# Sums over tokens of keys times rows, as three products of rounded and left-over parts

## The edit

The row and key operands of the sums get a rounded copy in float32r (`xh`, `kh`, made by ScalarE) and the rest (`xl`, `kl`, subtracted by GpSimd). Each product becomes xh·kh + xh·kl + xl·kh. The first head's product moves behind the attention output, next to the second. The three new buffers share space with half of the expert weights, so those of experts 4 to 7 are loaded at step 33, after the last sum over tokens.

```diff
+        with ExitStack() as keys:
+            keys.enter_context(nc.sbuf_tensor("first_experts", [128, ELATE * 2 * F], F32))
+            kh = keys.enter_context(nc.sbuf_tensor("kh", [128, NCH, HEADS * NF], F32R))
+            kl = keys.enter_context(nc.sbuf_tensor("kl", [128, NCH, HEADS * NF], F32R))
+            xl = keys.enter_context(nc.sbuf_tensor("xl", [128, 2, NCH, D], F32R))
         wv_all = ctx.enter_context(nc.sbuf_tensor("wv_all", [128, E, 2, F], F32))
...
+        xh = sb("xh", [128, 2, NCH, D], F32R)
# sync
-                    for e in range(E):
-                        sp.dma_start(wv_all[:, e, 0], ffw[e]).then_inc(s("weights_in"), 16)
-                        sp.dma_start(wv_all[:, e, 1], ffv[e]).then_inc(s("weights_in"), 16)
+                    expert_weights(range(ELATE))
+                if n == NPAIR + 1:
+                    sp.wait_ge(s("g_done"), 2 * NPAIR)
+                    expert_weights(range(ELATE, E))
# tensor
-                if b:
-                    pe.wait_ge(s("x_ones"), mb + 1)
-                    pe.wait_ge(s("k_exp"), NCH * mb + 1)
-                    at_least(pe, s("m_evac"), 4 * mb)
-                    context_head(pb, 0)
                 if a:
                     pe.wait_ge(s("ln1_x"), n + 1)
                     transpose_tokens(lambda ch: xtok[:, pc, ch], s("xt_done"))
...
-                    pe.wait_ge(s("k_exp"), NCH * mb + NCH)
-                    context_head(pb, 1)
+                    pe.wait_ge(s("x_low"), mb + 1)
+                    at_least(pe, s("m_evac"), 4 * mb)
+                    for i in range(2):
+                        pe.wait_ge(s("k_low"), NCH * mb + i + 1)
+                        context_head(pb, i)
+                    pe.wait_ge(s("k_low"), NCH * mb + NCH)
                     context_tails(pb)
...
             def context_head(p, i):
-                pe.matmul(bank[(6, 1)[i]][:, :], xtok[:, p, i], kf[:, i], start=True, stop=False)
+                o_ = bank[(6, 1)[i]]
+                pe.matmul(o_[:, :], xh[:, p, i], kh[:, i], start=True, stop=False)
+                pe.matmul(o_[:, :], xh[:, p, i], kl[:, i], start=False, stop=False)
+                pe.matmul(o_[:, :], xl[:, p, i], kh[:, i], start=False, stop=False)
 
             def context_tails(p):
-                for i in range(2):
-                    r = slice(64 * i, 64 * i + TAIL)
-                    t = pe.matmul(bank[(6, 1)[i]][:, :], xtok[r, p, 2], kf[r, 2], start=False, stop=True)
-                    t.then_inc(s("g_done"), 1)
+                for x_, k_, last in ((xh, kh, False), (xh, kl, False), (xl, kh, True)):
+                    for i in range(2):
+                        r = slice(64 * i, 64 * i + TAIL)
+                        t = pe.matmul(bank[(6, 1)[i]][:, :], x_[r, p, 2], k_[r, 2], start=False, stop=last)
+                        if last:
+                            t.then_inc(s("g_done"), 1)
# scalar
+                    at_least(ac, s("k_low"), NCH * mb)
                     for ch in range(NCH):
                         ac.wait_ge(s("k_mm"), NCH * mb + ch + 1)
                         ac.activation(kf[:, ch], bank[4 + ch % 2][:, :], ACT.Exp).then_inc(s("k_exp"), 1)
+                        ac.wait_ge(s("k_exp"), NCH * mb + ch + 1)
+                        ac.copy(kh[:, ch], kf[:, ch]).then_inc(s("k_high"), 1)
...
                     ac.copy(xT[:, pc, 0], bank[3][:, 0:NCH * 128]).then_inc(s("xT_high"), 1)
+                    ac.wait_ge(s("x_ones"), n + 1)
+                    at_least(ac, s("g_done"), 2 * (n - 1))
+                    ac.copy(xh[:, pc], xtok[:, pc]).then_inc(s("x_high"), 1)
# gpsimd
                     po.tensor_scalar(tokid[:], tokid[:], float(PT), 1.0, ALU.add, ALU.mult).then_inc(s("tok_next"), 1)
+                if b:
+                    for ch in range(NCH):
+                        wait_alone(po, setup_met, (s("k_high"), NCH * mb + ch + 1))
+                        po.tensor_tensor(kl[:, ch], kf[:, ch], kh[:, ch].bitcast(F32), ALU.subtract).then_inc(s("k_low"), 1)
+                if a:
+                    wait_alone(po, setup_met, (s("x_high"), n + 1))
+                    po.tensor_tensor(xl[:, pc], xtok[:, pc], xh[:, pc].bitcast(F32), ALU.subtract).then_inc(s("x_low"), 1)
+                if d:
                     wait_alone(po, setup_met, (s("sloti_ready"), md + 1), (s("w1_ready"), md + 1))
                     scatter((0,))
# experts: the split of the weights, on ScalarE and, alike, on VectorE
             if k == 0:
                 ac.wait_ge(s("conv_done"), NPAIR)
+                ac.wait_ge(s("weights_in"), 16 * 2 * ELATE)
+            if k == 2 * ELATE:
                 ac.wait_ge(s("weights_in"), 16 * 2 * E)
```

More of the change, by code:

```diff
@@ L24 @@
 F, E = 512, 8
+ELATE = 4
 NTOK = B * TOK
@@ L126, in build @@
         tokens(nc, x, gamma, beta, convw, convb, wqkv, wout, bout, proj, wg, ffw, ffv, ffw2, const, out, cst, counts, table,
-               wv_all, sorted_rows, bank)
+               wv_all, sorted_rows, bank, kh, kl, xl)
 def tokens(nc, x, gamma, beta, convw, convb, wqkv, wout, bout, proj, wg, ffw, ffv, ffw2, const, out, cst, counts, table,
-               wv_all, sorted_rows, bank):
+               wv_all, sorted_rows, bank, kh, kl, xl):
     with ExitStack() as ctx:
@@ L340, in load_group, with expert_weights @@
                                      ).then_inc(s("raw_in"), 16)
+            def expert_weights(which):
+                for e in which:
+                    sp.dma_start(wv_all[:, e, 0], ffw[e]).then_inc(s("weights_in"), 16)
+                    sp.dma_start(wv_all[:, e, 1], ffv[e]).then_inc(s("weights_in"), 16)
             sp.wait_ge(s("pads_zero"), 1)
@@ L1251, in lo_low @@
             if k == 0:
+                ve.wait_ge(s("weights_in"), 16 * 2 * ELATE)
+            if k == 2 * ELATE:
                 ve.wait_ge(s("weights_in"), 16 * 2 * E)
```

## What the kernel has to compute

```python
k_prime = exp(einsum('bhnd,fd->bhnf', k, proj))     # k = layernorm(h) @ Wk, 8 heads x 64 features
k_sum = k_prime.sum(axis=2)                         # over tokens
context = einsum('bhmf,bhmd->bhfd', k_prime, v)     # over tokens; v = layernorm(h) @ Wv
out = einsum('bhnf,bhfd->bhnd', q_prime, context) / (einsum('bhnf,bhf->bhn', q_prime, k_sum) + 1e-6)
h = h + out @ Wout.T + bout
...
for e in range(8):                                  # two experts count for each token
    y = y + gw[..., e] * ((silu(x @ W[e]) * (x @ V[e])) @ W2[e])
```

## The kernel as it stood

| | |
|---|---|
| median of 3 runs | 1268.02 us (1267.87 to 1274.33) |
| profiled execution, its own time | 1273.67 us |
| its span in the profile | 1271.7 us |
| TensorE busy | 1141.3 us, 90% |
| VectorE busy | 888.6 us, 70% |
| ScalarE busy | 574.8 us, 45% |
| GpSimd busy | 600.8 us, 47% |
| chain that ended last | PE 68%, DVE 8%, issue 8%, POOL 6%, SPq 4%, ACT 2% |
| DMA, mean; best of 40 slices | 52 GB/s; 169 GB/s |

### Profiler output for the unedited kernel

One profiled execution on the slowest core, in us unless ns is written; L12 is line 12 of the kernel. 1 busy time (PEld: TensorE's weight loads), 2 busy tenths in 40 slices (PEclk: granted clock), 3 DMA queues, 4 the chain that ended last, 5 costly groups with the idle time before them and its releaser, 6 DMA issues.

```text
span 1271.7 us, 30314 instructions
## 1 busy us (share of the span) xinstructions
PE 1141.3 (90%) x8352; PEld 960.0 (75%) x8353; DVE 888.6 (70%) x3191; ACT 574.8 (45%) x1317; POOL 600.8 (47%) x655
## 2 busy tenths in 40 slices
PE   4769999998999998999999972799999999999994
PEld 3647676766667675676677752799999999999994
DVE  5437778786787785787786757477777777777773
ACT  1453443532534434435433341455555555555552
POOL 0001444443443433535344445266666666666664
PEclk9579999998999998999999985799999999999998
DMA  8205121030030110210001014243444444343442
GB/s 149 47 19 169 31 56 44 26 75 26 21 79 21 53 45 27 54 46 31 28 28 31 25 34 125 53 54 55 53 56 53 55 53 56 51 58 50 58 52 25
DMA packets 87663, 65.84 MB, mean 52 GB/s; under 512 B 25914, under 2 KB 79994, under 8 KB 87582
## 3 DMA queue, kind: packets, MB, share of 16 engines
q0 software_dynamic: 32704, 24.99, 14.0%
q1 hardware_dynamic: 54878, 39.83, 12.9%
HBM read 33.07 MB, written 31.71 MB: 51 GB/s over the span
## 4 chain that ended last, share of the span: by engine, by line
PE 68%; DVE 8%; issue 8%; POOL 6%; SPq 4%; ACT 2%; DMA 2%; POOLq 0%; ACTq 0%; DVEq 0%
PE bank L1205 20%; PE bank L1217 13%; PE bank L564 6%; PE bank L518 5%; PE bank L636 3%; PE bank L623 3%; DVE patches L755 3%; POOL sorted_rows L1115 3%; PE bank L629 3%; PE bank L511 3%; PE bank L610 2%; SPq L333 2%; PE bank L461 2%; POOL rstd L1096 2%; PE bank L612 2%
## 5 line engine op out<-in xcount | busy, mean ns | idle before, releaser
L1346 POOL DMA_INDIRECT out_rows<-yo,dest x184 | 302.1, 1642 | 168.6 <-issue 116.9
L1115 POOL DMA_INDIRECT sorted_rows<-xrow_all,sloti x192 | 191.5, 997 | 235.0 <-DVE sloti L927 188.5
L1205 PE MATMUL bank<-xT_e,wv 128*128 128x256 f32 x2208 | 290.0, 287 | 0.9 <-DVE xT_e L1297 0.9
L1205 PEld LDWEIGHTS bank<-xT_e,wv 128*128 128x128 f32 x2208 | 273.0, 190 | 1.3 <-DVE xT_e L1297 1.3
L1304 DVE TENSOR_TENSOR hid<-sil,bank 128x256 f32<-128x256 f32 x368 | 155.0, 421 | 85.8 <-ACT sil L1275 77.4
L1275 ACT ACTIVATE sil<-bank 128x256 f32<-128x256 f32 x368 | 141.6, 385 | 161.5 <-PE bank L1205 154.0
L1217 PE MATMUL bank<-w,hid 128*128 x1472 | 179.5, 275 | 1.0 <-DVE hid L1304 1.0
L1217 PEld LDWEIGHTS bank<-w,hid 128*128 128x128 f32 x1472 | 171.5, 192 | 1.2 <-issue 1.2
L1032 ACT ACTIVATE attn<-bank 128x256 f32<-128x256 f32 x128 | 49.4, 386 | 163.4 <-PE bank L612 163.4
L755 DVE TENSOR_TENSOR patches<-bank,gam 128x416 f32<-128x416 f32 (+3 forms) x160 | 103.8, 757 | 27.7 <-PE bank L461 25.4
L1260 ACT CAST wv<-wv_all 128x1024 fp32r x92 | 96.3, 1046 | 40.5 <-issue 27.4
(11 more groups left out here) (183 smaller groups left out, 1941.8 us busy)
## 6 DMA issues: line engine op xcount, KB each, us to landing
xr<-sorted_rows SPq DMA_DIRECT2D x92, 130.0 KB
raw<-in_x SPq DMA_DIRECT2D x64, 84.5 KB
raw<-in_x SPq DMA_DIRECT2D x128, 39.0 KB
out_rows<-attn SPq DMA_DIRECT2D x64, 64.0 KB
sorted_rows<-xrow_all,sloti POOLq DMA_INDIRECT x192, 2.4
out_rows<-yo,dest POOLq DMA_INDIRECT x184
wv_all<-in_L_ffn_W SPq DMA_DIRECT2D x8, 256.0 KB, 4.9
wv_all<-in_L_ffn_V SPq DMA_DIRECT2D x8, 256.0 KB, 5.1
```

The source lines that it names most:

```text
L1115: po.indirect_dma_start(sorted_rows, bass.IndirectOffsetOnAxis(sloti[:, pd, j, ch:ch + 1], 0), xrow[:, pd, j, ch], None).then_inc(s(f"scat ...
L1205: q = pe.matmul(bank[fc][:, TT * m:TT * m + TT], wv[:, p, w_, m, cols], xT[:, p, x_], start=(w_ + x_ == 0), stop=(w_ == 1))
L1346: po.indirect_dma_start(out, bass.IndirectOffsetOnAxis(dest[:, p, a:a + 1], 0), yo[:, p, a], None, compute_op=ALU.add).then_inc(s(f"added{ ...
```

## Forecast, written ahead of the run

TensorE was taken as nearly always busy in the token stage, with most of the chain of waits. Terms of -7 + 12 + 3 + 2 = +10 us, taken as +7, gave 1275 us, range 1254 to 1293.

## On the chip

The kernel now needs 5.1% more time.

| | before | after |
|---|---|---|
| median | 1269.77 us (10 runs) | 1333.68 us (9 runs) |
| ratio | | 1.0511, interval 1.0487 to 1.0534 |
| profiled execution, its own time | 1273.67 us | 1331.84 us |
| its span | 1271.7 us | 1330.0 us |
| TensorE busy | 1141.3 us | 1135.8 us, 85% |

The changed kernel is 5.1% slower, well outside the range of 1254 to 1293 us. The first of the eight row pads that end the token stage is issued at 786.96 us before and at 846.00 us after: the token stage holds all of it. A step without image work took 19.56 us before (VectorE's reciprocal L807 starts at 718.12 and 737.68 us) and takes 21.62 us after (771.96 to 793.58 us).

A forecast was written before the change was run, and what follows sets the result against it.

The forecast's parts named there:

- Slower: Whole kernel: chance 0.46 of a slower time, against 0.29 for faster and 0.25 for same.
- GpSimd's four subtractions fall into its wait for slots: GpSimd in each token-stage step: the four added subtractions fit into time it already spends waiting; no cost in the sum.
- 0.7 us less of TensorE per step: Sums over tokens: six head products 1.44 us against 1.84, three pairs of tails 0.72 against 1.06.
- About 0.3 us is lost, since the first head no longer fills the wait: TensorE, each step: about 0.3 of the 0.7 us saved is lost at the wait for the normalised rows.
- 0.4 us had been expected as a gain: The 18 or so plain steps: 0.4 us less each, 7 us together.
- 1.8 us of ScalarE arrive nearly whole in the first steps, 12 us: First step of seven groups: three ScalarE passes of 0.61 us before the transposed rows' copy delay the next stage.
- The seven second steps lose about 0.5 us each: Second step of each group, with the image normalisation: about 0.5 us lost each, 3 us together.
- The late 2 MB hold VectorE for about 2 us: Late load at 169 GB/s takes 12.4 us, ends near 771 us and holds VectorE about 2 us, an estimate.
- The strongest way to a faster kernel: First-step delay is absorbed and all 32 steps keep 0.4 to 0.7 us: about 1253 us; chance of faster 0.29.

## Looking back

### Why the prediction was wrong

The forecast was 1275 us (1254 to 1293), with 12 us lost by ScalarE's roundings in the first step of each group of four; the kernel took 1333.68 us, 64 us more than before. The main cause is none that the forecast names: while a GpSimd subtraction that reads SBUF runs, VectorE's small operations with both inputs in SBUF wait for its end, and TensorE then waits for VectorE. With the subtractions left out and all else kept the kernel took 1285.68 us, so 48 of the 64 us are theirs; the subtractions alone, put into the kernel before, took it to 1315.18 us, 45 us more. The other 16 us are mostly the first head's new place: with the subtractions out and the head put back the kernel took 1270.62 us, level with the kernel before.

"Slower" had the highest chance, 0.46, and came true by luck: the reason given for it was ScalarE, and three quarters of the loss are GpSimd's. Without the subtractions the time of 1285.68 us would have been inside the range, but with plain steps (those without image work) that lost 0.4 us instead of gaining it.

Point by point:

- **"GpSimd's four subtractions fall into its wait for slots."** This is the step that failed. It put the four subtractions that the change gives GpSimd in each step at no cost. As a statement on GpSimd alone it held: its waits for the slots that VectorE computes for its scatters fell from 167.9 us (130 to 740 us before) to 46.2 us (130 to 790 us after). But what an engine does to another was not asked. `topf`, a VectorE operation on 6 numbers per row, went from 166 ns to a median of 1210 ns; VectorE's busy time rose by 81 us, from 888.6 to 969.9. The trace shows which operations are held: small ones with two SBUF inputs end with the subtraction in flight, while the attention product, with one input in PSUM, stays at its usual 0.5 us. With fills of 1379 ns in the same places, which write and don't read, `topf` stayed at 166 ns and the kernel at 1288.23 us. The Trainium skill, page "SBUF — State Buffer", section "Who interferes with whom", has this rule: a VectorE instruction with two SBUF inputs contends with a GpSimd instruction that reads SBUF and not with one that only writes; by the page's section "Summary: rules for kernel authors" the one that comes second waits until the first is done. By that rule, the runs agree on all three counts: `topf` took 1.21 us against 0.17 beside subtractions, 0.17 beside fills, and at most 0.45 us with the subtractions cut into pieces of 459 ns.
- **"0.7 us less of TensorE per step."** The direction held, the size did not quite: the products of both heads (the first 128 tokens of each image) took 1.50 us against 1.84, as expected nearly (1.44), those of the tails (the last 41 tokens) 0.90 against 1.06, where 0.72 was expected. That is 0.5 us. The tails of the two images do run side by side: their six products take less time than the six of the heads.
- **"About 0.3 us is lost, since the first head no longer fills the wait."** The wait is the right one, but it was mis-sized: the whole head had been nearly free. With it moved, TensorE's transposes of the normalised rows waited 0.57 us for VectorE in each of 22 steps, where before they did not wait. With only the head moved, in float32, the kernel before went from 1270.19 to 1299.18 us, 0.88 us in a plain step for a product of about 0.9 us. In the changed kernel's form, heads and tails on the chain take 2.39 us a step where one head and the tails took 2.01, so the plain steps would have lost 0.4 us even without the subtractions, where 0.4 us had been expected as a gain. With the head back the plain step took 19.25 us against 19.56: the gain of 0.3 us that the faster products can give. The fault was to sum TensorE's busy time, because TensorE has 68% of the chain; in a plain step the chain ahead of these products runs through GpSimd and VectorE, and the first head is not in it.
- **"1.8 us of ScalarE arrive nearly whole in the first steps, 12 us."** The roundings take 0.62 us each, as expected. The forecast read a wait of TensorE of 0.76 us in such a step; that is its weight loads alone, and its matmuls did not wait. In the changed kernel ScalarE's delay is not what binds: VectorE begins its subtraction 0.65 us after ScalarE's copy. The delay shows where nothing hides it. With the GpSimd subtractions out and the head put back, TensorE's matmuls waited for VectorE in the six first steps with image work, 1.33 to 1.44 us each, and these steps took 7.2 us more together than before. So the mechanism is real, at a little over half the size; how much of it is ScalarE's roundings alone was not isolated.
- **"The seven second steps lose about 0.5 us each."** In that same run each of the second steps took 0.3 to 1.0 us less than before. The loss did not show.
- **"The late 2 MB hold VectorE for about 2 us."** ScalarE was idle for 7.48 us until these expert weights had come, but the stretch from VectorE's last reciprocal to the row pads grew only from 25.46 to 25.83 us. The step ahead of it grew by 2.8 us, from 23.8 to 26.6. Most of that is not the load's: in the run with only the head moved, which loads nothing late, the same step took 26.0 us. The late load by itself was not tried.
- **The strongest way to a faster kernel** was that all steps keep 0.4 to 0.7 us, for about 1253 us. The best that was seen, without subtractions and with the head in place, is 0.3 us in plain steps and no change of the total.

### What to carry to other kernels

Before giving an idle engine work, look at what its neighbour does meanwhile: a 1.27 us GpSimd subtraction turned 0.17 us VectorE operations into waits for its end, while 176 us of fills on the same engine (from 600.4 to 776.8 us busy) cost under 3 us. When VectorE operations of a few numbers suddenly take about as long as a GpSimd instruction, the wait is hidden in their duration. And before moving a product, look which wait it fills where it stands, and whether one is left to fill where it goes: the same 0.9 us cost next to nothing in one place of a plain step and 0.88 us in the other.

### What the runs showed of the hardware

- VectorE's wait for GpSimd is counted as busy time of VectorE: 81 us of "busy" appeared without one new instruction.
- Fills, which only write, hold something else. With fills in place of the subtractions `esum`, a VectorE operation from SBUF to SBUF with one input and 3 numbers per row, took 631 ns on average against 158 without fills, while `topf` with its two inputs stayed at 166. It cost little: 1288.23 against 1285.68 us. Subtractions hold `esum` too where they meet it: 626 ns with the subtractions put into the kernel before. This is its row in the groups by line, with fills:

```profile
L927 DVE TENSOR_SCALAR esum<-egap 128x3 f32<-128x3 f32 x30 | 18.9, 631 | 0.0
```

- A GpSimd subtraction of 512 numbers per row took 1273 ns with two tensors as inputs and a float32r result, and 1041 ns with the same tensor twice and a float32 result; which of the two makes the difference was not tried. A piece of 128 took 459 ns. By a straight line through 512 and 128 numbers some 190 ns of each are fixed (an estimate from these two times).
- Six float32r tail products on 41 rows, 512 columns each, take 0.90 us in three pairs: 0.30 a pair, against 0.23 for one head product on 128 rows.
